# A decoder layer on one core: sixteen DRAM copies of the float mask, loads in three slots, and relu with the last sum on VectorE

### What does this kernel compute?

```python
def attn(x):                                   # a linear recurrence over the tokens
    h = einsum('btd,ed->bte', x, w_in) + b_in
    state_t = sigmoid(a) * state_{t-1} + b * h_t
    return einsum('btd,ed->bte', states, w_out) + b_out

def xattn(passage, question, q_mask):          # cross attention to the context
    scores = einsum('bph,bqh->bpq', passage, question)
    a = softmax(scores * mask) * mask
    alpha = a / (sum(a) + 1e-13)
    out = einsum('bpq,bqh->bph', alpha, question)
    return relu(einsum('bph,oh->bpo', out, map_W) + map_b)

def ffn(x):                                    # the 96 tokens with the highest score go through the block
    scores = einsum('bld,d->bl', x, w_router)
    top_idx = top_k(scores, 96)
    return x.at[top_idx].set(gelu(einsum('bkd,de->bke', x[top_idx], w_block)))

x = x + attn(layernorm(x))
x = x + xattn(layernorm(x), ctx, mask)
x = x + ffn(layernorm(x))
```

### What was edited?

The mask is stored to sixteen copies in DRAM, and each copy is read by 8 of the 128 partitions. The buffers that loads fill (xT_in, root_all, cT_in, mask_all) have three slots in place of two, with semaphores for each slot; a load waits for the use of the slot three groups before. In SyncE's loop the store of a group's roots stands ahead of the load of the next group's tokens. Seven loads of weights and constants move from ScalarE's queue to SyncE's. The relu on ScalarE and the sum on GpSimd that followed it become one scalar_tensor_tensor of VectorE (maximum with 0, then add). The order of the stages within a step is another one on all four compute engines, and some stages stand a step later (scan, invert, stats3, guess, centre2, add_bias, turn_x1).

```diff
@@ -13,6 +13,8 @@
 P = 128
 J = 4
 U = 2
+UL = 3
+COPIES = 16
 V = 8
...
@@ -75,11 +77,11 @@
-        xT_in = sb("xT_in", [P, U, J, S])
-        root_all = sb("root_all", [P, U, J, S])
+        xT_in = sb("xT_in", [P, UL, J, S])
+        root_all = sb("root_all", [P, UL, J, S])
-        cT_in = sb("cT_in", [P, U, J, Q])
-        mask_all = sb("mask_all", [P, U, J, Q])
+        cT_in = sb("cT_in", [P, UL, J, Q])
+        mask_all = sb("mask_all", [P, UL, J, Q])
...
@@ -213,8 +215,9 @@
         def has(g):
             return 0 <= g < NG

-        def landed(g):
-            return 16 * (g // U + 1)
+        def landed(g, first=0):
+
+            return 16 * len(range(g % UL, g + 1, UL)) - 16 * len(range(g % UL, first, UL))

         def wait_group(eng, signal, g):
             eng.wait_ge(signal, g + 1)
@@ -261,52 +264,80 @@

             def store_mask():
                 sp.wait_ge(mask_cast, 1)
-                sp.dma_start(masks, mask_nat[:]).then_inc(mask_stored, 16)
+                sp.dma_start(masks.rearrange("c b q -> b c q"), mask_nat[:].unsqueeze(1).broadcast_to([B, COPIES, Q])).then_inc(mask_stored, 16)
+
+            def load_bias():
+                sp.dma_start(w_outT[:], w_outT_dram).then_inc(w_out_loaded, 16)
+                sp.dma_start(bout_all[:], b_out.rearrange("(o d) -> o d", o=1).broadcast_to([P, D])).then_inc(bout_loaded, 16)
+
+            def load_map():
+                sp.dma_start(mapWT[:], map_WT).then_inc(map_loaded, 16)
+                sp.dma_start(mask_turned_int[:], maskT_dram).then_inc(mask_columns_loaded, 16)
+
+            def load_rest():
+                sp.dma_start(mapb_all[:], map_b.rearrange("(o d) -> o d", o=1).broadcast_to([P, D])).then_inc(mapb_loaded, 16)
+                sp.dma_start(block_in[:, 0:D], w_block).then_inc(block_loaded, 16)
+                sp.dma_start(block_in[:, D:D + 1], w_router.rearrange("(d o) -> d o", o=1)).then_inc(block_loaded, 16)

             def load_tokens(g):
                 if has(g):
-                    wait_slot(sp, bn1_done, g)
-                    sp.dma_start(xs[:, g], x[g]).then_inc(x_loaded[g % U], 16)
+                    wait_slot(sp, bn1_done, g, UL)
+                    sp.dma_start(xs[:, g], x[g]).then_inc(x_loaded[g % UL], 16)

             def load_turned(g):
                 if has(g):
-                    wait_slot(sp, xTs_ready, g)
-                    sp.dma_start(xT_in[:, g % U], xT[g]).then_inc(xT_loaded[g % U], 16)
+                    wait_slot(sp, xTs_ready, g, UL)
+                    sp.dma_start(xT_in[:, g % UL], xT[g]).then_inc(xT_loaded[g % UL], 16)

             def load_context(g):
                 if has(g):
-                    wait_slot(sp, masked_ready, g)
+                    wait_slot(sp, masked_ready, g, UL)
+                    sp.dma_start(cT_in[:, g % UL], cT[g]).then_inc(cT_loaded[g % UL], 16)
+
+            def load_mask_rows(g):
+                if has(g):
+                    wait_slot(sp, masked_ready, g, UL)
                     if g == 0:
                         sp.wait_ge(mask_stored, 16)
-                    sp.dma_start(cT_in[:, g % U], cT[g]).then_inc(cT_loaded[g % U], 16)
-                    sp.dma_start(mask_all[:, g % U], masks[J * g:J * (g + 1)].unsqueeze(0).broadcast_to([P, J, Q])
-                                 ).then_inc(mask_loaded[g % U], 16)
+                    rows = masks[:, J * g:J * (g + 1)].rearrange("c b q -> c (b q)").unsqueeze(1)
+                    sp.dma_start(mask_all[:, g % UL], rows.broadcast_to([COPIES, P // COPIES, J * Q])
+                                 ).then_inc(mask_loaded[g % UL], 16)

             def store_roots(g):
                 if has(g) and g >= DIRECT:
                     wait_root(sp, rstd_ready, g, LN1)
                     sp.dma_start(roots[g].rearrange("j t -> t j"), stat(rstd, g, LN1), allow_slow_non_contiguous=True
-                                 ).then_inc(root_stored[g % U], 16)
+                                 ).then_inc(root_stored[g % UL], 16)

             def load_roots(g):
                 if has(g) and g >= DIRECT:
-                    wait_slot(sp, xTs_ready, g)
-                    sp.wait_ge(root_stored[g % U], landed(g) - 16 * (DIRECT // U))
-                    sp.dma_start(root_all[:, g % U], roots[g].unsqueeze(0).broadcast_to([P, J, S])).then_inc(root_loaded[g % U], 16)
+                    wait_slot(sp, xTs_ready, g, UL)
+                    sp.wait_ge(root_stored[g % UL], landed(g, DIRECT))
+                    sp.dma_start(root_all[:, g % UL], roots[g].unsqueeze(0).broadcast_to([P, J, S])).then_inc(root_loaded[g % UL], 16)

             load_tokens(0)
             load_mask()
             load_turned(0)
             load_tokens(1)
+            load_bias()
             load_turned(1)
             store_mask()
             load_context(0)
-            for kk in range(2, LAST + 1):
-                load_tokens(kk)
-                store_roots(kk - 1)
-                load_context(kk - 1)
-                load_turned(kk)
-                load_roots(kk - 1)
+            load_map()
+            load_mask_rows(0)
+            load_tokens(2)
+            load_context(1)
+            load_mask_rows(1)
+            load_turned(2)
+            for g in range(2, NG):
+                store_roots(g)
+                load_tokens(g + 1)
+                load_context(g)
+                load_mask_rows(g)
+                load_turned(g + 1)
+                load_roots(g)
+                if g == 2:
+                    load_rest()
             for n in range(NG // 2):
                 sp.wait_ge(finished, n + 1)
                 sp.dma_start(out[n], result(n)).then_inc(stored, 16)
...
@@ -370,22 +401,15 @@
                 nc.gpsimd.tensor_tensor(xn2[:, g % U], xs[:, g], mean.unsqueeze(2).broadcast_to([P, J, D]),
                                         ALU.subtract).then_inc(xn2_ready, 1)

-            def sum_x2(g):
-                if not has(g):
-                    return
-                wait_group(pool, att_clipped, g)
-                nc.gpsimd.tensor_tensor(xs[:, g], att[:, g % U], xs[:, g], ALU.add).then_inc(x2_ready, 1)
-
             def keep(g):
                 wait_group(pool, xn3_turned, g)
                 nc.gpsimd.tensor_tensor(xn3[:, g], xs[:, g], xn3[:, g], ALU.add).then_inc(kept_ready, 1)

             for kk in range(FIRST, LAST + 1):
+                centre2(kk - 4)
                 scale_turned(kk - 2)
-                sum_x2(kk - 6)
-                centre2(kk - 3)
                 mask_context(kk - 2)
-                add_bias(kk)
+                add_bias(kk - 2)
             for g in range(EARLY, NG):
                 keep(g)

...
@@ -483,32 +500,25 @@
                                                 scale=stat(rstd, g, LN3)[:, j:j + 1])
                 last.then_inc(xn3_ready, 1)

-            def clip_attended(g):
-                if not has(g):
-                    return
-                wait_group(act, att_ready, g)
-                nc.scalar.activation(flat(att[:, g % U]), flat(att[:, g % U]), ACT.Relu).then_inc(att_clipped, 1)
-
             def gelu(pair):
                 act.wait_ge(gate_ready, 2 * pair + 2)
                 nc.scalar.activation(result(pair), result(pair), ACT.Gelu_apprx_tanh).then_inc(gelu_ready, 1)

+            exp_a()
             copy_w_in()
-            exp_a()
             for kk in range(FIRST, LAST + 1):
+                guess(kk - 4)
+                if kk - 4 == -LEAD:
+                    make_decay()
+                copy_x2(kk - 8)
                 copy_x1(kk - 4)
-                copy_x2(kk - 8)
-                clip_attended(kk - 6)
                 norm3(kk - 7)
                 if kk - 7 == NG - 1:
                     gelu(0)
+                copy_mapped(kk - 3)
+                copy_probs(kk - 5)
                 copy_gate(kk - 8)
-                copy_probs(kk - 5)
                 exponentials(kk - 4)
-                copy_mapped(kk - 3)
-                guess(kk - 3)
-                if kk - 3 == -LEAD:
-                    make_decay()
             for pair in range(1, NG // 2):
                 gelu(pair)

...
@@ -627,6 +637,13 @@
                 wait_group(dve, o_done, g)
                 wait_group(dve, biased, g)
                 nc.vector.tensor_tensor(xs[:, g], o_ps[:], xs[:, g], ALU.add).then_inc(x1_ready, 1)
+
+            def sum_x2(g):
+                if not has(g):
+                    return
+                wait_group(dve, att_ready, g)
+                nc.vector.scalar_tensor_tensor(flat(xs[:, g]), flat(att[:, g % U]), 0.0, flat(xs[:, g]), ALU.max,
+                                               ALU.add).then_inc(x2_ready, 1)

             def maximum(g):
                 if not has(g):
@@ -691,30 +708,31 @@
                 nc.vector.tensor_tensor(result(pair), result(pair), stream(pair), ALU.add).then_inc(finished if first else summed_here, 1)

             for kk in range(FIRST, LAST + 1):
+                stats3(kk - 7)
```

(77 more changed lines are left out.)

### What does the profiler show before the change?

One profiled execution on the slowest core, in us unless ns is written; L12 is line 12 of the kernel. 1 busy time (PEld: TensorE's weight loads), 2 busy tenths in 40 slices (PEclk: granted clock), 3 DMA queues, 4 the chain that ended last, 5 costly groups with the idle time before them and its releaser, 6 DMA issues.

```text
span 265.3 us, 3034 instructions
## 1 busy us (share of the span) xinstructions
PE 151.0 (57%) x880; PEld 127.9 (48%) x880; DVE 147.2 (55%) x383; ACT 120.9 (46%) x281; POOL 99.1 (37%) x95
## 2 busy tenths in 40 slices
PE   1276326374759396686929386946099965153000
PEld 0144315272739295666928375936087864142000
DVE  1487315173646275464826264836079754667993
ACT  0402204051717264918544527649037996477300
POOL 3038042516271538182626084462265312530000
PEclk9999858686867777959786868899659999755555
DMA  5557694959496839698885979598620000002565
GB/s 158 151 190 20 40 204 34 156 55 144 61 113 58 159 91 116 131 77 144 50 163 33 149 51 164 61 99 118 73 42 0 0 1 2 0 0 79 179 196 179
DMA packets 28695, 24.83 MB, mean 94 GB/s; under 512 B 9735, under 2 KB 22791, under 8 KB 28679
## 3 DMA queue, kind: packets, MB, share of 16 engines
q1 hardware_dynamic: 27104, 24.21, 62.0%
q10 hardware_dynamic: 1575, 0.43, 0.7%
HBM read 20.38 MB, written 4.25 MB: 93 GB/s over the span
## 4 chain that ended last, share of the span: by engine, by line
DMA 55%; DVE 13%; issue 9%; ACT 8%; PE 5%; SPq 4%; ACTq 2%; POOL 1%; DVEq 1%
DMA roots<-rstd 55%; ACT xn L482 3%; DVE gate L683 2%; SPq L269 2%; DVE rstd L573 2%; PE wide L853 2%; SPq L295 1%; DVE gate L691 1%; DVE att L599 1%; DVE refining L571 1%; PE wide L869 1%; ACT gate L475 1%; DVE refining L569 1%; ACT probs L453 1%; DVEq L42 1%
## 5 line engine op out<-in xcount | busy, mean ns | idle before, releaser
L606 DVE BATCH_NORM_STATS2 bn<-xs 128x6 f32<-128x256 f32 x96 | 36.0, 420 | 73.2 <-DMA xs<-in_x 52.3
L805 PE MATMUL h_ps<-xTs,w_inT 128*128 128x512 f32 x32 | 28.9, 1000 | 60.3 <-POOL xTs L341 60.3
L341 POOL TENSOR_TENSOR xTs<-xT_in,root_all 128x512 f32<-128x512 f32 x14 | 17.7, 1262 | 98.6 <-issue 98.6
L805 PEld LDWEIGHTS h_ps<-xTs,w_inT 128*128 128x128 f32 x32 | 7.3, 283 | 62.8 <-POOL xTs L341 62.8
L429 ACT ACTIVATE log_var<-bn,eps_col 128x12 f32<-128x12 f32 (+2 forms) x22 | 6.8, 307 | 67.1 <-DVE bn L606 67.1
L853 PEld LDWEIGHTS wide<-c_mapped,probsT 120*128 120x128 f32 x128 | 26.1, 286 | 15.3 <-issue 10.9
L482 ACT ACTIVATE xn<-xs,shift,rstd 128x128 f32<-128x128 f32 x64 | 26.3, 483 | 6.8 <-DVE shift L575 6.7
L853 PE MATMUL wide<-c_mapped,probsT 120*128 120x129 f32 x128 | 26.5, 375 | 3.0 <-ACT probsT L462 2.9
L377 POOL TENSOR_TENSOR xs<-att,xs 128x512 f32<-128x512 f32 x16 | 20.2, 1266 | 15.0 <-ACT att L490 15.0
L453 ACT ACTIVATE probs<-s_ps,negmax,rstd 128x120 f32<-128x120 f32 x64 | 23.6, 459 | 3.3 <-DVE negmax L638 3.3
L361 POOL TENSOR_TENSOR xs<-xs,bias 128x512 f32<-128x512 f32 x16 | 20.3, 1268 | 13.0 <-DVE bias L545 13.0
(11 more groups left out here) (74 smaller groups left out, 259.4 us busy)
## 6 DMA issues: line engine op xcount, KB each, us to landing
xs<-in_x SPq DMA_DIRECT2D x16, 256.0 KB, 5.3
xT_in<-in_xT SPq DMA_DIRECT2D x16, 256.0 KB, 8.9
out<-gate SPq DMA_DIRECT2D x8, 512.0 KB, 3.5
cT_in<-in_cT SPq DMA_DIRECT2D x16, 240.0 KB, 11.0
mask_all<-masks SPq DMA_DIRECT2D x16, 240.0 KB, 11.0
root_all<-roots SPq DMA_DIRECT2D x14, 256.0 KB, 4.6
roots<-rstd SPq DMA_DIRECT2D x14, 2.0 KB, 11.4
w_in_raw<-in_w_inT ACTq DMA_DIRECT2D x1, 64.0 KB, 3.2
```

The source lines that it names most:

```text
L606: last = nc.vector.bn_stats(pair, xs[:, g, j:j + 2].rearrange("p j d -> p d j"))
L805: nc.tensor.matmul(flat(h_ps[:]), w_inT[:], flat(xTs[:, g % U]), start=True, stop=True).then_inc(h_done, 1)
```

### How fast was the old version?

| | before |
|---|---|
| median of 3 runs | 268.55 us (267.23 to 275.41) |
| the profiled execution, its own time | 267.12 us |
| its span in the trace | 265.3 us |
| PE, DVE, ACT, POOL busy | 151.0, 147.2, 120.9, 99.1 us |
| chain that ended last, largest share | DMA roots<-rstd 55% |
| DMA moved | 24.83 MB, mean 94 GB/s |

### What was predicted before the run?

It took a DRAM round trip of the root store as the bound; tokens behind it make the loop about 16.5 us in place of 12.0, some 58 us more over thirteen periods, start and drain about even: 322 us, range 242 to 342.

### What happened to the run time?

Change in run time: +27.6%.

After the change the kernel takes 341.36 us (median of 4, 340.44 to 343.63), against 270.6 us before (median of 4): a ratio of 1.2755, 95% interval 1.2637 to 1.2874. (Some executions of a kernel come out some per cent longer than its others, whatever the kernel; ratios that are given with an interval compare the shorter executions alone, so 1.2755 is not 341.36 / 270.6.) It is slower by 71 us. The forecast was 322 us, 242 to 342 us: the side and the mechanism were right, the size was 19 us short, and the time lies at the upper end of the range (1.2755 times the 268.55 us known when the forecast was made is 342.5 us).

What follows compares the result with a forecast made beforehand.

Steps and rivals of the forecast that it cites:

- the mechanism: SyncE's loop: tokens issued behind the root store land late, so tokens, statistics, root and store run in series; slower, chance 0.54.
- bound by the store of the roots: SyncE's loop: a DRAM round trip of store, wait for landing, then broadcast load and next group's work; 12.0 us between stores.
- the mask's hot reads: Mask loads: not the cause, as DMA moved 314 GB/s with two masks among the loads; sixteen copies remove little.
- the sum of the loop: SyncE's loop: tokens, statistics, root, store in series, about 16.5 us in place of 12.0; over thirteen periods some 58 us more.
- its own row: Profile row of the context load right behind the root store, 12.1 us; from it tokens land about 11 to 12 us after the store.
- the added sum: Between tokens' landing and root: the change's extra sum makes the stretch a little more than 4.9 us.
- The 4.9 us: Time from the start of the tokens' statistics (114.56) to the root (119.49), taken as the series' term from landing to root.
- Start and drain: Ends of the kernel: fused relu and sum shorten the drain by perhaps 3 us; larger mask store lengthens the start about as much.
- the tokens slip past the small writes: SyncE's loop, faster case, chance 0.37: store's 9.7 us plus about 0.8 us issue, 10.5 us a period, about 248 us total.
- the small writes hold up what follows: Root store in the loop: 9.7 us with idle queues, and the context load right behind it takes 12.1 us.

Runs made afterwards that it cites:

- the packed extra store: Kernel before with roots stored in rows of 16 bytes, plus an unread store of 512 packed 4-byte roots ahead of the next tokens' load: 266.49 us, ratio 0.9973.
- the spread one: Kernel before with roots stored in rows of 16 bytes, plus an unread store of 512 roots, each in 64 bytes of its own: 198.37 us, 0.748 of before's median.

### Why was the prediction right in kind and short in size?

The main cause of the 71 us is the order of two transfers. The change puts the load of the next group's tokens behind the store of the roots, 512 writes of 4 bytes side by side in DRAM. The loads that are issued behind this store land after it, so the tokens land 12.2 us after their issue in place of 5.3. Tokens, their statistics, the root and its store then follow one another, where before the tokens and the root were ready while the last store was in flight. With the tokens put ahead of the store again, and all else of the change kept, the kernel took 255.57 us where before took 256.87; with the two exchanged in the kernel before alone, 1.255 (1.240 to 1.270) of before's time.

- That the loop was bound by the store of the roots, its landing and what SyncE issues after it, was right. With the store's numbers laid in rows of 16 bytes, and nothing else changed, the kernel before fell to 0.705 (0.697 to 0.714) of its time, and the loop from 12.5 to 7.7 us on the profiled runs.
- That the mask's hot reads (one row read by all 128 partitions) were not the cause, and copies therefore worth little, was right. One copy in place of sixteen left the ratio at 1.282 (1.269 to 1.296), and sixteen copies added to the kernel before with rows of 16 bytes left the mask's landing at 5.2 us against 5.1.
- The step that failed is the sum of the loop: tokens' landing, then statistics and root, "about 16.5 us in place of 12.0". It measured 18.76 in place of 12.52. The terms were the right ones, and too small. For the landing the prediction took 11 to 12 us after the store, below its own row (12.1 us for the context load in that place); it was 12.2 us after an issue that itself comes 0.4 us behind the store. From the landing to the root it took 4.9 us, "a little more with the added sum"; it is 6.2 us in most periods (142.16 to 148.34). And 12.2 us of landing, 6.2 to the root and about 0.5 of issue is 18.9.
- The 4.9 us were those of one short period, and the new order of stages was not priced. Over the twelve such periods of the trace of before that stretch is 4.6 to 6.5 us, 5.8 on average, which cost nothing there since it passed inside the store's flight. In the changed order VectorE does both sums, the maximum, two groups' statistics and the scan in that stretch. With the store put ahead of the tokens in the kernel before, in its own order, the root followed 4.5 us after the landing on average and the loop was 16.5 us; with the whole change but one copy of the mask, in the same set of runs, it was 5.9 us and 17.7 us.
- The size of the total is in part luck. Over 13 periods, 18.76 against 16.5 is 29 us; the 12.0 of one period before, where the mean was 12.52, takes 7 of them back. Start and drain were taken as even, 3 us gained in the drain by the fused sum and 3 lost at the start to the larger mask store. They measured 6.0 us less from the last store to the end and 1.0 us less at the start: 7 us on the other side. Moreover the prediction's own sum, 268.55 us and 58 more, is 327 us; its forecast of 322 is lower, without a reason given.
- Which of the moved operations gave the 6 us was not tried apart. The relu and sum on VectorE alone, in the kernel before with rows of 16 bytes, gave 0.718 (0.713 to 0.723) of before against 0.705 (0.697 to 0.714) without them, in another set of runs, so no gain that shows.
- The way to be faster that the prediction named, with a chance of 0.37 for a faster kernel, was that the tokens slip past the small writes. Behind the store in one queue they did not: 12.2 us. With the store moved to ScalarE's queue the kernel took 1.075 of before's median: tokens issued in the same instant landed in 2.7 us, and those issued 3.2 us after the store in 11.9, though they stood in another queue. That agrees with the Trainium skill, DMA: Bandwidth & Descriptors, section "Issuing engines are not separate DMA queues", by which transfers of all issuing engines run on the same 16 DMA engines.

The prediction read correctly that the small writes hold up what follows. It did not see that a 2 KB store of this layout is itself avoidable: the larger gain lay in the layout of the scratch tensor, 30% of the kernel's time, and on top of that layout the rest of the change, with the tokens first, brought nothing that shows (0.718 against 0.705 of before in one set of runs).

### What carries over to other kernels?

In a queue that holds a slow transfer, ask what stands behind it, and issue what the next round needs ahead of it: two exchanged lines were worth a quarter of the time before (1.255). When a change turns an overlap into a series, price every term of the series anew, over several periods of the trace: work that cost nothing inside the overlap (here the way from tokens to root) counts in full. When a small store takes 10 us, look at how its elements lie in DRAM before anything else; give neighbours of one writer one contiguous row, and let the reader take the stride (GpSimd's multiply went from 1.27 to 1.53 us by it, in a loop that fell from 12.5 to 7.7 us). A change that brings two waits into series shows in the waits of the issuing engine: 7.6 us for the root became 106.5, while the wait for the store's landing stayed (87.4 and 100.6).

### What did the runs show of the hardware that I had not expected?

512 writes of 4 bytes packed side by side in 2 KB of DRAM take about 10 us to land (10.1 on the page of after) and hold up loads issued behind them to 11 us and more: 12.2 us in their own queue, 11.9 in another one. The same 512 writes with each number in 64 bytes of its own land in 5.2 us behind a 256 KB load, and the tokens behind them in 5.1. As 128 writes of 16 bytes the 2 KB land in 2.3 us.

The time does not go into the packets of the store as the profile records them. In the kernel after, the store issued at 129.46 has landed by 139.16, when the load that waits for it goes out. The DMA view has 528 packets under 512 B between 130 and 131 (its line below), and 7 between 131 and 139.

```profile
DMA packets 528, 0.00 MB, mean 2 GB/s; under 512 B 528, under 2 KB 528, under 8 KB 528
```

After them the DMA engines move at most 74 GB/s until about 2 us after the store has landed, and then the loads come at up to 340 GB/s. Stretches of 1 us (stretch, length, granted clock of TensorE, DMA share, GB/s):

```profile
132.00:133.00 1.00, 1.00 0.00 0
...
135.00:136.00 1.00, 1.00 1.32 34
...
138.00:139.00 1.00, 1.00 0.40 26
...
140.00:141.00 1.00, 0.93 0.48 28
...
142.00:143.00 1.00, 0.50 1.21 340
```

From 132 to 134 nothing moves; from 135 to 141 the engines show as busy (a share of 0.34 to 1.32) and yet move only 22 to 34 GB/s.

The Trainium skill, DMA: Bandwidth & Descriptors, section "Specifications", says that transfers below 512 B are done as read, modify and write. That covers packed and spread writes alike, and yet the time of the whole kernel is 0.997 of before with the packed extra store and 0.748 with the spread one. Why neighbours hinder one another, in the DMA engines or at the DRAM, no run here tells apart.
